# A decoder layer on one Trainium2 core: masked high query parts written by ScalarE, a bias product over 128 rows, and three moves

## The chip, the core and the metric

The kernel runs as one program on one core of a Trainium2 chip. The metric is the device time of one execution in microseconds. Inputs are drawn once; every execution does the same work. Engines are called TensorE (PE, its weight loads PEld), VectorE (DVE), ScalarE (ACT), GpSimd (POOL) and SyncE (SP).

## The reference

Batch 2, 256 tokens of width 256, 512 context tokens, 16 heads of 16. Three blocks, each followed by a layer norm; the last two are the ones that matter here:

```python
x = layernorm(x + attn(x))            # gated rotary similarity, no softmax
q, k, v = proj(x, Wq, bq), proj(ctx, Wk, bk), proj(ctx, Wv, bv)    # 16 heads
probs = softmax(where(attend, clip(q @ k.T / 4, -50, 50), -10000))
delta = clip(residual_scale, 0, 0.3) * ((probs @ v) @ Wo.T + bo)
x = layernorm(x + layernorm(delta) * ln_gamma + ln_beta)
g, u = (x @ gate_w.T) * gate_s, (x @ up_w.T) * up_s                # width 704
out = layernorm(x + ((silu(g) * u) @ down_w.T) * down_s)
```

## The kernel before

Everything lies in SBUF; tiles are 128 partitions by the free size. The work of each engine is one list in program order, written out by hand, and engines meet through semaphores. PSUM has 8 banks. `plan()` (L92 to L122) names every job of TensorE in order with its banks; `begin(job)` on TensorE waits until the jobs that had those banks before were read (`taken`), and `filled`/`full` tell the reader that a job is done.

Batch 0 goes first up to its scores: layer norm, the k/v products, the gate, x1 and its transposes, then q = x1 Wq (`q_proj`, L1128, two products of an fp32 matmul that runs as two instructions each). The score products, value products and feed-forward products are split: each operand is a high part in fp32r and a low remainder, and three products high-high, high-low, low-high are summed. For q, heads 0, 2, 4.. and 1, 3, 5.. are separated by a mask: `take_q` (L410, ScalarE) adds the bias and writes q_sb, `split_q_high` (L725, VectorE) writes the two masked high halves, `split_q_low` (L733, VectorE) the remainders. There are four such chunks, (b, c) with b the batch and c the half of the width.

Attention runs in 16 steps s for each batch, two steps make a unit w. `scores` (L1170) makes the transposed scores of one unit, in products over 32 rows each, four at a time; ScalarE makes one exponential of 128x1024 for each step (L533) and VectorE clips it (L869); `weigh` (L1203) multiplies by v. Steps of batch 0 alternate between two pairs of banks, those of batch 1 between three. Six weight buffers are in turn. Into this stream other jobs are laid: on TensorE by `side_jobs` (L70) after the weighings of a unit, on ScalarE and VectorE by `if b == .. and s == ..` behind the exponential or the clip of that step (L536 to L562, L870 to L924). ScalarE's list holds the copies of gate, up and down weights there: `down_weights(n)` (L470) writes the high part of three of six chunks, `down_negative(n)` (L474) its negative; POOL then adds the fp32 weights by an accumulating DMA (`low`, L354) and so gets the low part. POOL's queue also has the inverse roots of the layer norms (L335, L391), in order.

After both halves of the heads are turned (`turn_pv`, `normalise_heads`, `turn_heads`, VectorE) `out_proj` (L1216) multiplies by Wo. It begins with the bias: one_rows (2x128, ones) times bo_parts (2x256, the bias in two parts), which starts the accumulation. For batch 0 it is run for each tile of 128 tokens in the stream of batch 1 (jobs delta(0,0) and delta(0,1), bank 7), for batch 1 for both tiles at once, between up(0,0) and gate(0,1).

x2 of batch 0 is transposed (`transposes`, L1036, job x2t) as a side job of unit 6 of batch 1, after that unit's weighings; ScalarE reads it after the last exponential (`x2_high`), VectorE makes the low part (`x2_low`). Then gate, up and down products of batch 0, x2t of batch 1, and the same for batch 1, the last layer norm and the output.

```python
                if w % KT == 0:
                    pe.wait_ge(*taken("k", b, c))
                    pe.wait_ge(q_high_ready, DC * b + c + 1)
```

## Time and profile before

| | |
|---|---|
| median of 3 runs | 111.68 us (111.35 to 111.99) |
| profiled execution | 111.64 us, span 109.7 us |
| granted TensorE clock, mean | 0.997 |
| busy PE, DVE, ACT, POOL | 102.5, 88.8, 74.2, 26.2 us |
| instructions | 2260 |

The span runs from the first to the last instruction of the core; the execution's own time is 1.9 us longer. All times of the trace count from the span's start. Busy times are sums; an engine's row in a timeline merges consecutive instructions of one group, with its start, its length and how many there are. TensorE's ends are modelled, and rows of consecutive products overlap. What stands in brackets is idle time ahead of the first of a row, and what ended it.

### The profile page before, as it was taken

The numbers are of one execution on the slowest core, as the hardware profiler recorded it, in microseconds if no ns is written. First come the engines' busy times: TensorE is split into PE (matmuls) and PEld (weight loads), VectorE is DVE, ScalarE is ACT, GpSimd is POOL, SyncE is SP. The second block draws the span as 40 slices with busy tenths as digits, with TensorE's granted clock in tenths as the row PEclk, the third lists the DMA queues.
The fourth block names the chain that finished last, engine by engine and source line by source line (L and its number), as shares of the span: only waits on it lengthen the run. The fifth ranks groups of instructions, "written<-read, shape, count | busy, mean of one in ns | idle before, by whom it ended". The sixth has DMA issues, their size and how long they took to land. (4 is left out here: it accounts for less than half of the span.)

```text
span 109.7 us, 2260 instructions
## 1 busy us (share of the span) xinstructions
PE 102.5 (93%) x843; PEld 70.9 (65%) x843; DVE 88.8 (81%) x219; ACT 74.2 (68%) x112; POOL 26.2 (24%) x42
## 2 busy tenths in 40 slices
PE   6999999998999999999999999999999999999930
PEld 6846567756755654766544453453879998999820
DVE  0737995898888999999899999997978995637482
ACT  3233999949688988898888998999723422434620
POOL 4004943857208100640000035210302030200000
PEclk9999999999999999999999999999999999999998
DMA  3999999999931970079000000000095000020002
GB/s 88 274 277 345 282 412 409 311 307 231 226 56 34 205 152 0 0 149 185 6 0 0 6 0 0 0 0 6 3 179 108 6 0 0 0 96 0 6 0 96
DMA packets 8058, 12.22 MB, mean 111 GB/s; under 512 B 880, under 2 KB 5360, under 8 KB 8048
## 3 DMA queue, kind: packets, MB, share of 16 engines
q1 hardware_dynamic: 6336, 8.13, 23.1%
q0 software_dynamic: 1280, 3.80, 18.3%
q10 hardware_dynamic: 432, 0.15, 0.5%
q8 instruction: 7, 0.11, 0.4%
q14 instruction: 3, 0.02, 0.1%
HBM read 7.75 MB, written 0.52 MB: 75 GB/s over the span
## 5 line engine op out<-in xcount | busy, mean ns | idle before, releaser
L533 ACT ACTIVATE weights<-ps,mask_bias 128x1024 f32<-128x1024 f32 x32 | 33.7, 1112 | 5.4 <-PE ps L1184 5.4
L869 DVE TENSOR_SCALAR weights<-weights 128x1024 f32<-128x1024 f32 x32 | 21.5, 684 | 2.1 <-ACT weights L533 2.0
L1210 PE MATMUL ps<-weights,v_sb 128*17 128x256 f32 x256 | 17.5, 382 | 0.6 <-DVE weights L869 0.5
L1210 PEld LDWEIGHTS ps<-weights,v_sb 128*17 128x17 f32 x256 | 5.6, 96 | 10.2 <-issue 5.2
L335 POOL TENSOR_TENSOR rstd<-var_eps,power 128x2 f32<-128x2 f32 x6 | 5.0, 829 | 22.6 <-DVE var_eps L612 22.6
L1184 PE MATMUL ps<-q_high,k_high 32*128 32x512 f32 x64 | 9.0, 493 | 0.3 <-issue 0.3
L494 ACT ACTIVATE hidden_high<-silu 128x512 fp32r<-128x512 f32 x6 | 3.8, 632 | 8.1 <-DVE silu L941 5.7
L574 ACT ACTIVATE silu<-ps,col 128x256 f32<-128x256 f32 (+1 forms) x12 | 5.0, 466 | 6.0 <-PE ps L1048 6.0
L391 POOL TENSOR_TENSOR rstd<-var_eps,power 128x1 f32<-128x1 f32 x4 | 3.6, 894 | 19.7 <-DVE var_eps L817 15.3
L1088 PE MATMUL ps<-w_in_sb,z_t 128*128 128x512 f32 x16 | 7.9, 616 | 0.0
L1184 PEld LDWEIGHTS ps<-q_high,k_high 32*128 32x128 f32 x64 | 3.7, 181 | 6.1 <-issue 5.6
L1048 PE MATMUL ps<-x_high,gate_high 128*128 128x256 f32 x24 | 7.1, 297 | 0.4 <-DVE x_low L928 0.2
L1184 PE MATMUL ps<-q_high,k_low 32*128 32x512 f32 x64 | 7.4, 394 | 0.0
L1184 PE MATMUL ps<-q_low,k_high 32*128 32x512 f32 x64 | 7.3, 397 | 0.0
L344 POOL TENSOR_TENSOR crossed<-kv,sin 128x128 f32<-128x128 f32 x8 | 5.0, 646 | 9.5 <-DMA sin<-rope_sin 7.4
L1048 PE MATMUL ps<-x_low,gate_high 128*128 128x256 f32 x24 | 6.8, 282 | 0.0
L1048 PE MATMUL ps<-x_high,gate_low 128*128 128x256 f32 x24 | 6.8, 282 | 0.0
L1048 PE MATMUL ps<-down_high,hidden_high 128*128 128x256 f32 x20 | 5.9, 297 | 0.2 <-DVE hidden_high L950 0.2
L1048 PE MATMUL ps<-x_high,up_high 128*128 128x256 f32 x20 | 5.7, 283 | 0.0
L1048 PE MATMUL ps<-x_low,up_high 128*128 128x256 f32 x20 | 5.7, 283 | 0.0
L1048 PE MATMUL ps<-x_high,up_low 128*128 128x256 f32 x20 | 5.7, 283 | 0.0
L440 ACT ACTIVATE squares<-kv 128x256 bf16<-128x256 f32 x8 | 3.2, 407 | 3.6 <-DVE kv L665 3.6
(175 smaller groups left out, 261.6 us busy)
## 6 DMA issues: line engine op xcount, KB each, us to landing
ctx_sb<-ctx_t SPq DMA_DIRECT2D x2, 512.0 KB, 7.1
w_in_sb<-w_in SPq DMA_DIRECT2D x3, 256.0 KB, 3.5
gate_sb<-gate_t SPq DMA_DIRECT2D x1, 768.0 KB, 10.0
down_sb<-down_t SPq DMA_DIRECT2D x1, 768.0 KB, 17.8
gate_low<-gate_sb POOLq DMA_DIRECT2D x1, 768.0 KB, 7.3
down_low<-down_sb POOLq DMA_DIRECT2D x1, 768.0 KB, 5.8
row<-rows SPq DMA_DIRECT2D x1, 640.0 KB, 8.9
up_sb<-up_t SPq DMA_DIRECT2D x1, 640.0 KB, 12.4
```

Source lines behind the costliest of these rows:

```text
L335: nc.gpsimd.tensor_tensor(rstd[:, b, :], var_eps[:, b, :], power[:, 0:TT], ALU.pow).then_inc(rstd_ready, 1)
L344: last = nc.gpsimd.tensor_tensor(crossed[:, t, :, odd::2], kv[:, t, :, 1 - odd:ROT:2], sin[:, t, odd::2].unsqueeze(1).to_broadcast([P, 2, ...
L391: nc.gpsimd.tensor_tensor(rstd[:, b, t:t + 1], var_eps[:, b, t:t + 1], power[:, 0:1], ALU.pow).then_inc(rstd_ready, 1)
L440: nc.scalar.activation(squares[:, t, n, :], kv[:, t, n, :], ACT.Square, accum_out=norm_sq[:, b, t, n:n + 1]).then_inc(norms_ready[b], 1)
L494: nc.scalar.activation(hidden_hl[0][:, 2 * m:2 * m + 2], silu[:, n % 2], ACT.Copy).then_inc(hidden_high_ready, 1)
L533: nc.scalar.activation(weights[:, (e - 1) % NE], ps[:, k0:k0 + 2, :].rearrange("p a (h s) -> p (a h) s", h=2), ACT.Exp, scale=SCORE_SCALE, ...
L574: last = nc.scalar.activation(silu[rows, n % 2, i, :], ps[rows, bank("gate", b, m), S * i:S * (i + 1)], ACT.Silu, scale=col[rows, C_GS + f ...
L869: nc.vector.tensor_scalar(w, w, E_HIGH, E_LOW, ALU.min, ALU.max).then_inc(clipped, 1)
L1048: last = nc.tensor.matmul(dst, stationary(u, i), moving(w, i), start=(first and n == 0), stop=(end and n == len(terms) - 1))
L1088: last = nc.tensor.matmul(ps[:, bank("kv", b, t), :], z_t[:, i, P * n:P * (n + 1)], w_in_sb[:, i, D:3 * D], start=(i == 0), stop=(i == DC ...
L1184: ins = nc.tensor.matmul(ps[:, bank("scores", b, s) + r, :].rearrange("p (h s) -> p h s", h=2), k_hl[u][rows, c, keys], q_hl[v][rows, :, c ...
L1210: last = nc.tensor.matmul(ps[32 * j:32 * j + HD + 1, bank("pv", b, c), S * half:S * (half + 1)], v_sb[:, b * KT + kt, (2 * c + half) * HG ...
```

## The change

Six edits:

- q_high of the chunks (0,0) and (1,1) is written by ScalarE from PSUM (`take_q_high`: the mask as scale, the masked bias as bias), ahead of `take_q` of the same chunk; VectorE writes only the low parts of these. The masked bias is made once by two small VectorE instructions in `constants`. q_high_ready becomes a semaphore for each chunk.
- The first half of q_proj(0,1) goes ahead of the first scores (it stood after first_v(2)), and its bank 5 is waited for there.
- The bias operands have 128 partitions, the last 126 of bo_parts zero (POOL writes them at the start). For batch 1 the bias product runs over 128 rows. For batch 0 it stays at 2 rows, but one product of 512 columns with tile 0 covers both tiles.
- x2t of batch 0 goes ahead of the two weighings of the same unit (unit 14 of 16, counted from 0).
- down_weights(0) moves from step 13 to step 7 of batch 0, down_negative(0) from step 5 of batch 1 to step 13 of batch 0, down_weights(1) from step 7 of batch 1 to behind the last exponential, down_negative(1) from there to behind silus(0,0).
- The accumulating DMA of the down weights is split in two of 384 KB; the first stands on POOL's queue ahead of the inverse roots of batch 0, the second where the whole was. TensorE waits for the first before the first down products, for the second before the next ones.

```diff
 WARM_UP = 8
+X2T_UNIT = 2 * UNITS - 2
...
                 5: [(("q", 1, 0), 4), (("v", 1, 2), 6)], 6: [(("q", 1, 1), 5)]}.get(w, [])
-    return {6: [(("x2t", 0), 2)]}.get(w, [])
+    return []
...
-    jobs += scores_of(0)
-    jobs += [(("v", 0, 2), [4]), (("q", 0, 1), [5])]
+    jobs += [(("q", 0, 1), [5])] + scores_of(0)
+    jobs += [(("v", 0, 2), [4])]
...
             jobs += [(("delta", 0, u - UNITS - 1), [7])]
+        if u == X2T_UNIT:
+            jobs += [(("x2t", 0), [2])]
...
         q_sb = sb("q_sb", [P, DC, S])
+        bq_half = sb("bq_half", [P, 2, DC])
         w_gated = sb("w_gated", [P, DC, D])
-        one_rows = sb("one_rows", [2, P], F32R)
+        one_rows = sb("one_rows", [P, P], F32R)
...
         first_std = sb("first_std", [P, TT])
-        bo_high, bo_parts = (sb(name, [2, D], F32R) for name in ("bo_high", "bo_parts"))
+        bo_high, bo_parts = sb("bo_high", [2, D], F32R), sb("bo_parts", [P, D], F32R)
...
         k_high_ready = sem("k_high_ready")
-        q_high_ready = sem("q_high_ready")
+        q_high_ready = [[sem(f"q_high_ready{b}{c}") for c in range(DC)] for b in range(B)]
+        bias_halves = sem("bias_halves")
...
         up_high_ready, up_low_ready = sem("up_high_ready"), sem("up_low_ready")
-        down_low_ready = sem("down_low_ready")
+        down_low_ready = [sem(f"down_low_ready{n}") for n in range(FC // DOWN_RUN)]
...
             nc.gpsimd.memset(one_rows[:].bitcast(F32), 1.0)
+            nc.gpsimd.memset(bo_parts[:].bitcast(F32), 0.0)
...
                                         ALU.mult).then_inc(pair_ready[b], 1)
+            def low_down(n):
+                run = slice(DOWN_RUN * n, DOWN_RUN * (n + 1))
+                pool.wait_ge(down_negated, n + 1)
+                nc.gpsimd.dma_start(down_hl[1][:, run], down_sb[:, run],
+                                    accum_op=ALU.add).then_inc(down_low_ready[n], 16)
...
             x1_shifted(1)
+            low_down(0)
...
                     inverse_root_of(0, t)
-            pool.wait_ge(down_negated, FC // DOWN_RUN)
-            low(down_hl, down_sb[:], down_low_ready)
+            low_down(1)
...
+            def take_q_high(b, c):
+                act.wait_ge(*filled("q", b, c))
+                act.wait_ge(bias_halves, 1)
+                if b > 0:
+                    act.wait_ge(*filled("scores", b - 1, 2 * KT * (c + 1) - 1))
+                for half in range(2):
+                    ins = nc.scalar.activation(q_hl[0][:, half, c, :], ps[:, bank("q", b, c), 0:S], ACT.Identity,
+                                               scale=col[:, C_HALF + half:C_HALF + half + 1],
+                                               bias=bq_half[:, half, c:c + 1])
+                ins.then_inc(q_high_ready[b][c], 1)
...
             gate_high(1)
+            take_q_high(0, 0)
...
                         up_high(1)
+                        down_weights(0)
...
                         take_q(1, 0)
-                        down_weights(0)
+                        down_negative(0)
                     if b == 0 and s == 15:
+                        take_q_high(1, 1)
                         take_q(1, 1)
-                    if b == 1 and s == 5:
-                        down_negative(0)
-                    if b == 1 and s == 7:
-                        down_weights(1)
...
             nc.scalar.preload_act_table(ACT.Silu)
-            down_negative(1)
+            down_weights(1)
...
                     last.then_inc(tail_silu, 1)
-            for m in range(FC // 2):
+            silus(0, 0)
+            down_negative(1)
+            hidden_high(0, 0)
+            for m in range(1, FC // 2):
...
                                         ALU.max, ALU.min).then_inc(res_ready, 1)
+                for half in range(2):
+                    last = nc.vector.tensor_scalar(bq_half[:, half, :], col[:, C_BQ:C_BQ + DC],
+                                                   col[:, C_HALF + half:C_HALF + half + 1], None, ALU.mult)
+                last.then_inc(bias_halves, 1)
...
                                                   col[:, C_HALF + half:C_HALF + half + 1], None, ALU.mult)
-                ins.then_inc(q_high_ready, 1)
+                ins.then_inc(q_high_ready[b][c], 1)
             def split_q_low(b, c):
-                dve.wait_ge(q_high_ready, DC * b + c + 1)
+                dve.wait_ge(q_high_ready[b][c], 1)
+                dve.wait_ge(*taken("q", b, c))
...
                 dve.wait_ge(bo_high_ready, 1)
+                dve.wait_ge(ones_ready, 1)
...
                                              col[0:2, C_PART:C_PART + 1], None, ALU.mult))
-                nc.vector.scalar_tensor_tensor(out=bo_parts[:], in0=bo_high[:], scalar=col[0:2, C_PART + 1:C_PART + 2],
+                nc.vector.scalar_tensor_tensor(out=bo_parts[0:2], in0=bo_high[:], scalar=col[0:2, C_PART + 1:C_PART + 2],
...
             cosine_terms(1, 1)
-            split_q_high(0, 0)
...
                     if b == 0 and s == 15:
-                        split_q_high(1, 1)
...
                     pe.wait_ge(*taken("k", b, c))
-                    pe.wait_ge(q_high_ready, DC * b + c + 1)
+                    pe.wait_ge(q_high_ready[b][c], 1)
...
                 pe.wait_ge(bo_parts_ready, 1)
-                n = len(tiles)
-                nc.tensor.matmul(ps[:, bank(*job), D * tiles[0]:D * (tiles[-1] + 1)].rearrange("p (t d) -> p t d", t=n),
-                                 one_rows[:], bo_parts[:].unsqueeze(1).to_broadcast([2, n, D]), start=True, stop=False)
+                if tiles[0] == 0:
+                    rows = slice(0, P if b > 0 else 2)
+                    nc.tensor.matmul(ps[:, bank(*job), :].rearrange("p (t d) -> p t d", t=TT), one_rows[rows, :],
+                                     bo_parts[rows].unsqueeze(1).to_broadcast([P if b > 0 else 2, TT, D]), start=True,
+                                     stop=False, skip_group_check=True)
...
                         last = nc.tensor.matmul(ps[:, bank(*job), D * t:D * (t + 1)], ctx_out_t[:, i, P * t:P * (t + 1)],
-                                                wo_sb[:, i, :], start=False, stop=(t == tiles[-1] and i == DC - 1))
+                                                wo_sb[:, i, :], start=False, stop=(t == tiles[-1] and i == DC - 1),
+                                                skip_group_check=True)
                 last.then_inc(*full(*job))
-            side = {"x2t": lambda b: transposes(("x2t", b), x2, x2_ready[b], 2),
-                    "x1t": lambda b: transposes(("x1t", b), x1, x1_ready[b], 2),
+            side = {"x1t": lambda b: transposes(("x1t", b), x1, x1_ready[b], 2),
...
                     out_proj(0, ("delta", 0, u - UNITS - 1), [u - UNITS - 1])
+                if u == X2T_UNIT:
+                    transposes(("x2t", 0), x2, x2_ready[0], 2)
...
                     side[job[0]](*job[1:])
+            q_proj(0, 1, [0])
...
             first_v(2)
-            q_proj(0, 1, [0])
...
             inner("up", up_hl, 0, 2)
-            pe.wait_ge(down_low_ready, 16)
+            pe.wait_ge(down_low_ready[0], 16)
...
             down(0, 1, first_chunks)
+            pe.wait_ge(down_low_ready[1], 16)
```

## Rows read from the trace of the kernel before

**Rows 1.** page, busy us by engine, share of the span and instructions

```profile
PE 102.5 (93%) x843; PEld 70.9 (65%) x843; DVE 88.8 (81%) x219; ACT 74.2 (68%) x112; POOL 26.2 (24%) x42
```

**Rows 2.** busy by stretch: length, then PE, PEld, DVE, ACT, POOL, clock

```profile
28.44:59.00 30.56, 30.35 (x308) 18.59 (x308) 28.64 (x65) 26.55 (x33) 5.78 (x6) 1.00 0.43 83
58.80:67.17 8.37, 8.10 (x90) 4.21 (x94) 8.02 (x22) 7.71 (x8) 1.56 (x3) 1.00 0.01 2
```

**Rows 3.** timeline: start us, us, engine, line, op; 67 to 75

```profile
67.17 8.40 ACT L533 ACTIVATE weights<-ps,mask_bias 128x1024 f32<-128x1024 f32 x8 [0.35 <-PE ps L1184]
...
74.50 0.66 PE L1041 MATMUL ps<-ident,x2b 128*128 128x128 f32 x4
```

**Rows 4.** timeline, TensorE, 25 to 30

```profile
25.05 1.89 PE L1097 MATMUL ps<-z_t,w_in_sb 128*128 128x256 f32 x8
...
27.23 0.51 PE L1184 MATMUL ps<-q_high,k_high 32*128 32x512 f32 x4 [0.28 <-issue]
...
30.10 0.59 PE L1133 MATMUL ps<-x_t,wq_sb 128*128 128x256 f32 x2
```

**Rows 5.** timeline, ScalarE and VectorE, 25 to 29

```profile
25.40 0.46 ACT L414 ACTIVATE q_sb<-ps,col 128x256 f32<-128x256 f32 x1
...
25.89 0.97 DVE L730 TENSOR_SCALAR q_high<-q_sb,col 128x256 fp32r<-128x256 f32 x2 [0.28 <-ACT q_sb L414]
...
26.90 0.88 DVE L736 SCALAR_TENSOR_TENSOR q_low<-q_sb,col,q_high 128x256 fp32r<-128x256 f32 x2
...
28.44 2.12 ACT L533 ACTIVATE weights<-ps,mask_bias 128x1024 f32<-128x1024 f32 x2 [1.05 <-PE ps L1184]
```

**Rows 6.** one line's instructions: ns min/median/max, first and last start

```profile
L432 ACT ACTIVATE z_t<-ps,col x1: 565/565/565, 15.9 to 15.9; 128x256 f32<-128x256 f32 x1
...
L414 ACT ACTIVATE q_sb<-ps,col x4: 459/472/476, 25.4 to 55.4; 128x256 f32<-128x256 f32 x4
...
L730 DVE TENSOR_SCALAR q_high<-q_sb,col x8: 335/343/977, 25.9 to 57.1; 128x256 fp32r<-128x256 f32 x8
```

**Rows 7.** the exponential at 42.90, groups by line, DMA issues

```profile
42.90 2.12 ACT L533 ACTIVATE weights<-ps,mask_bias 128x1024 f32<-128x1024 f32 x2 [0.50 <-PE ps L1184]
...
L473 ACT ACTIVATE down_high<-down_sb 128x768 fp32r<-128x768 f32 x2 | 1.7, 840 | 0.0
...
down_low<-down_sb POOLq DMA_DIRECT2D x1, 768.0 KB, 5.8
```

**Rows 8.** timeline, 56 to 60

```profile
56.30 2.12 ACT L533 ACTIVATE weights<-ps,mask_bias 128x1024 f32<-128x1024 f32 x2 [0.43 <-PE ps L1184]
...
57.83 0.50 PE L1184 MATMUL ps<-q_high,k_high 32*128 32x512 f32 x4
...
58.24 0.69 DVE L869 TENSOR_SCALAR weights<-weights 128x1024 f32<-128x1024 f32 x1
...
58.84 4.13 ACT L533 ACTIVATE weights<-ps,mask_bias 128x1024 f32<-128x1024 f32 x4 [0.42 <-PE ps L1184]
...
60.01 0.18 PEld L1184 LDWEIGHTS ps<-q_high,k_high 32*128 32x128 f32 x2 [0.20 <-ACT weights L533]
```

**Rows 9.** timeline, TensorE, bias and output products, last gate product

```profile
63.81 0.38 PE L1221 MATMUL ps<-bo_parts,one_rows 2*128 2x256 f32 x1
...
64.12 1.13 PE L1226 MATMUL ps<-wo_sb,ctx_out_t 128*128 128x256 f32 x4
...
79.85 0.28 PE L1048 MATMUL ps<-x_low,up_high 128*128 128x256 f32 x1
...
79.97 0.28 PE L1048 MATMUL ps<-x_high,up_low 128*128 128x256 f32 x1
...
80.18 0.49 PE L1221 MATMUL ps<-bo_parts,one_rows 2*128 2x512 f32 x1
...
80.60 1.59 PEld L1226 LDWEIGHTS ps<-wo_sb,ctx_out_t 128*128 128x128 f32 x8 [0.24 <-DVE ctx_out_t L808]
...
92.36 0.38 PE L1048 MATMUL ps<-x_high,gate_high 128*128 128x256 f32 x1 [0.23 <-DVE x_low L928]
```

## The prediction

> **What bounds the kernel now.** I read first the busy line: TensorE busy 93%, VectorE 81%, ScalarE 68% [rows 1]. That is an average over stages, so next come the busy times by stretch [rows 2]. From 28.44 to 59.00 TensorE is busy 30.35 of 30.56 us: it works through a fixed order without a hole, and ScalarE, busy 26.55, waits for it. From 58.80 to 67.17 TensorE has 8.10 of 8.37. Its granted clock is 1.00 in both, the 2.4 GHz level, so the clock is no term here. What follows is another matter: eight exponentials of 8.40 us run back to back from 67.17 [rows 3]. So three things can move the end: a later or earlier start of the exponentials at 28.4, TensorE's own instructions up to 67.2, and TensorE's stream in the feed-forward part behind 77. ScalarE's time alone counts only from 67.17 to 75.6, and the change takes nothing away there.
>
> The profiled execution took 111.64 us around a span of 109.7, 1.9 outside it. The median of the runs shown is 111.68, so a shift of the span is added to 111.64.
>
> **Part 1, the first scores.** TensorE ends aq(1) at 25.05 + 1.89 = 26.94 and stands 0.28 until the scores at 27.23, which wait for VectorE's two masked writes (25.89 to 26.86) [rows 4, 5]. After the change ScalarE writes both from PSUM and q_sb third. No row shows this form; the nearest have scale and bias as columns (565 ns) or bias only (459 to 476 ns) [rows 6]. Consecutive ScalarE rows overlap by about 0.1 (take_q ran from 25.40 for 0.46; two exponentials of 1.11 take 2.12), so I take 0.47 each, bounds 0.36 and 0.57. The masked halves are then ready at 25.40 + 2 x 0.47 = 26.34, q_sb at about 26.8. The scores could start at 26.94, but the change also puts half of q_proj(0,1) ahead of them: two instructions, which before filled 30.10 to 30.69; the eight of aq(1), of the same form, took 1.89, so 0.235 each [rows 4]. It waits for q_sb's bank (26.8, just in time) and gives 26.94 + 0.47 + 0.1 = 27.5 for the scores, 0.25 later than 27.23. q_low is 0.88 after q_sb [rows 5], 27.7, and only the third group of these scores needs it. At 30.10 little is won in exchange: scores(1) also waits for the second exponential, which ends at 28.44 + 2.12 = 30.56 [rows 5], and this end moves along. **Term +0.25**; bounds -0.28 (the whole wait goes) and +0.6 (q_sb is third in the queue and TensorE waits for it). Since TensorE has no hole up to 59, all of it arrives there.
>
> **Part 2, the copies of the down weights.** The first copy goes from step 13 to step 7, its negative from batch 1 to step 13, where it takes the place of the copy. At step 7 ScalarE gets 0.84 more (0.74 with the overlap) against an idle time of 0.50 before the exponential at 42.90 [rows 7]: that exponential is 0.25 late, less by what TensorE is late already. The next exponentials found ScalarE idle too, so what is left of it is covered there. Term 0, bounds 0 and +0.15. The two copies removed from batch 1 (each 0.84) stood before exponentials that waited for TensorE, so they give nothing. The second pair lands behind the last exponential, where one copy already stood; its negative, behind the first silu, fills a wait for VectorE's gating. On POOL's queue the first half's accumulate now waits ahead of the inverse roots, from step 13 on, and POOL, busy 24% [rows 1], has nothing else queued between the shift of x1 and the roots of batch 1's first steps: covered. The accumulate of 768 KB took 5.8 us [rows 7], half of it should take less. It is issued at about 80.6, and before the down product needs it TensorE still has eight output products (1.6 us) and 54 gate, up and first down products at 0.12 each [rows 9], so until about 88.7: 2 us spare. Without this cover the down product would stop; bound +0.3, taken 0. The new zeroing on POOL and two tiny multiplies at the start hide behind the first loads.
>
> **Part 3, q_high(1,1) at step 15.** ScalarE would be free at 56.30 - 0.43 = 55.87 [rows 8]. It now has 0.94 more, and q arrives 0.25 late: the exponential of step 0 of batch 1 starts near 57.0, ends near 58.1 instead of 57.4. The second half of the scores at 57.83 (58.08 shifted) needs the bank it frees. That is just met: **+0.05**, bounds 0 and +0.45. VectorE is rid of two writes of 343 ns [rows 6], but its clip at 58.24 waits for the late exponential, so the clip ends at 58.8 instead of 58.93. The relief of VectorE thus arrives as 0.13 only, and the next scores hang on the exponential begun at 58.84, not on VectorE [rows 8]. Term 0, bounds -0.4 and 0.
>
> **Part 4, the bias product.** Two rows of weights and 256 columns hold TensorE from 63.81 to 64.12, 0.31; 512 columns hold it from 80.18 to 80.60, 0.42 [rows 9]. So 256 columns are 0.11 and the rest, 0.20, is the changeover from a product over 2 rows to one over 128. In batch 0 one product of 512 columns replaces two of 256: +0.11 at the first tile, and 0.31 gone at the second, of which I give back 0.06 for the changeover from the scores: **-0.14**, bounds -0.20 and 0. The Trainium skill (TensorEngine Tiling (Array Packing), Key Properties) says that a change of tiling mode drains TensorE, while staying in a mode does not. By it the changeover at the second tile is paid with the bias or without, part 4's term in batch 0 is 0, and the sum is 111.6 instead of 111.5. The wait for VectorE's centring ahead of 63.81 stays, at worst at its old time, since VectorE is 0.13 ahead there. In batch 1 the product runs over 128 rows between others over 128: both changeovers go. The stream before it ends at 79.97 + 0.12 = 80.09 (0.12 is the spacing from 79.85 to 79.97); with 0.21 for 512 columns the output products start at 80.30 instead of 80.60: **-0.30**, bounds -0.42 and 0 (if the turned heads, not the bias, set 80.60, as the trace's releaser has it [rows 9]). I take the bias, because the first of these products needs only the first half of the heads, ready long before, and 0.42 - 0.31 fits the columns exactly. Later TensorE waits 0.23 for x_low at 92.36 [rows 9]; that chain begins at x2's transposes, which follow in TensorE's order, so it comes earlier too.
>
> **Part 5, x2's transposes** go ahead of two weighings. ScalarE reads their result behind the last exponential, at 67.17 + 8.40 = 75.57, while they ended at 74.50 + 0.66 = 75.16 [rows 3]: nothing waits. Term 0, bounds -0.1 and +0.1.
>
> Sum: 0.25 + 0.05 - 0.14 - 0.30 = -0.14; 111.64 - 0.14 = **111.5**.
>
> **The rivals.** (a) Faster: the first scores are not delayed (TensorE takes the two q products inside the 0.28 hole and the drain it has there anyway: -0.1 instead of +0.25), and VectorE's relief reaches the heads and the output products at 61 (-0.3). Sum -0.8, 110.9. For it speak the hole ahead of 27.23 and that the clip at 58.24 came 0.8 after its exponential had ended; against it, that the scores at 60.01 waited for ScalarE [rows 8].
> (b) Slower: ScalarE becomes what the scores wait for. If the two masked writes take 0.57 each without overlap, q_sb is ready at 27.0, the scores start at 27.7 (+0.5), and at step 15 the exponential of batch 1 ends at 58.7 instead of 57.4, holding the second half of the scores (+0.35); with 0.1 at step 7 and -0.30 at the bias the sum is +0.65, 112.3. It decides once the exponential of step 0 ends behind 58.2. The 565 ns speak for the size [rows 6], the idle 0.43 and 0.50 against. The Trainium skill (ScalarE: Activation LUTs, Rules for kernel authors) has the same in general: multiplies and adds belong on VectorE. The trace agrees in the price, a median of 343 ns on VectorE against 565 ns on ScalarE [rows 6].
> (c) Nothing: all edits lie beside the bound, or the bias product gains nothing because the heads set 80.60: 111.6 to 111.8.
>
> **Numbers.** A measurement here tells 0.5%, 0.56 us, from no change. My forecast 0.55 (own range 111.1 to 111.9), (a) 0.20, (b) 0.16, (c) 0.09. Range 110.9 to 112.3: it reaches both rivals' values and leaves out their halves beyond. Faster: (a) and a little of the forecast, 0.22; slower: (b) and a little, 0.17; within 0.5%: 0.61.
>
> **What would show it.** Right: the first scores near 27.5 and the first exponential near 28.7; no wait in TensorE up to 59; exponentials of step 0 of batch 1 near 57.0; the eight-exponential run starting within 0.2 of 67.17; output products of batch 1 0.2 behind their bias product. Wrong: the first exponential at or before 28.4, a run of exponentials starting before 66.7 (VectorE's relief counted), TensorE waiting for ScalarE near 58 or 27 (b), or for the second half of the down weights near 89.

## The result, and the profile after

The changed kernel took 110.80 us (110.53 to 111.10, six runs), the one before 111.69 (111.35 to 112.03, six runs, beside it): ratio 0.9909 [0.9884, 0.9933], **0.9% or 0.89 us faster**. The forecast was 111.5 and "no change", range 110.9 to 112.3: wrong, and the result is below the range by 0.1. Run again later (d1_after), in twelve runs, it took 111.13 against 111.72, ratio 0.9948 [0.9918, 0.9978]. Four more kernels of this study whose traces agree with the changed one within 0.1 us (c2, e6, e7, e9) have 0.9937 to 0.9955, so the first six runs stand alone at the low end, and the change is worth 0.5 to 0.7 us rather than 0.9. The profiled executions have spans of 108.8 and 109.7. Some executions of every kernel are slow, over 1.5% longer than the fastest: the ratios leave them out, the medians do not, and the profile of e8_q10_scalar is of one, so that only its differences between marks are used.

From the page of the changed kernel, its busy line and the group of exponentials:

```profile
PE 101.4 (93%) x842; PEld 70.1 (64%) x842; DVE 87.6 (81%) x217; ACT 75.7 (70%) x116; POOL 27.5 (25%) x44
...
L555 ACT ACTIVATE weights<-ps,mask_bias 128x1024 f32<-128x1024 f32 x32 | 33.6, 1114 | 4.3 <-PE ps L1211 4.3
```

Against [rows 1] ScalarE has 1.5 us more, VectorE 1.2 less and TensorE 1.1 less. Totals don't tell where the 0.97 between the two spans went, so the starts are followed along the span. First the timeline where the first scores begin (against [rows 4, 5]):

```profile
25.01 1.89 PE L1124 MATMUL ps<-z_t,w_in_sb 128*128 128x256 f32 x8
...
25.36 1.01 ACT L434 ACTIVATE q_high<-ps,bq_half,col 128x256 fp32r<-128x256 f32 x2
26.25 0.47 ACT L425 ACTIVATE q_sb<-ps,col 128x256 f32<-128x256 f32 x1
...
26.78 0.30 PEld L1160 LDWEIGHTS ps<-x_t,wq_sb 128*128 128x128 f32 x2 [0.28 <-ACT q_sb L425]
...
26.83 0.88 DVE L764 SCALAR_TENSOR_TENSOR q_low<-q_sb,col,q_high 128x256 fp32r<-128x256 f32 x2 [1.27 <-ACT q_sb L425]
...
27.41 0.50 PE L1211 MATMUL ps<-q_high,k_high 32*128 32x512 f32 x4
...
27.98 0.41 PE L1211 MATMUL ps<-q_low,k_high 32*128 32x512 f32 x4
...
28.48 1.11 ACT L555 ACTIVATE weights<-ps,mask_bias 128x1024 f32<-128x1024 f32 x1 [0.22 <-PE ps L1211]
```

The scores start at 27.41, 0.18 later than before, and the first exponential at 28.48, only 0.04 later. In the kernel before, the third group of these scores had to wait for q_low, and so had its weight load:

```profile
27.83 0.19 PEld L1184 LDWEIGHTS ps<-q_low,k_high 32*128 32x128 f32 x4 [0.30 <-DVE q_low L736]
```

All four of ScalarE's masked writes, each with its own duration (against [rows 6]):

```profile
L434 ACT ACTIVATE q_high<-ps,bq_half,col x4: 551/557/567, 25.4 to 55.9; 128x256 fp32r<-128x256 f32 x4
```

Then the stretch where batch 1 begins (against [rows 8, 9, 3]):

```profile
56.71 3.27 ACT L555 ACTIVATE weights<-ps,mask_bias 128x1024 f32<-128x1024 f32 x3
...
57.86 0.69 DVE L897 TENSOR_SCALAR weights<-weights 128x1024 f32<-128x1024 f32 x1
...
60.03 0.50 PE L1211 MATMUL ps<-q_high,k_high 32*128 32x512 f32 x2 [0.20 <-ACT weights L555]
...
60.61 0.40 PE L1249 MATMUL ps<-bo_parts,one_rows 2*128 2x512 f32 x1
...
63.55 0.40 PE L1211 MATMUL ps<-q_low,k_high 32*128 32x512 f32 x4
...
63.88 1.13 PE L1255 MATMUL ps<-wo_sb,ctx_out_t 128*128 128x256 f32 x4
...
63.99 2.12 ACT L555 ACTIVATE weights<-ps,mask_bias 128x1024 f32<-128x1024 f32 x2 [1.00 <-PE ps L1211]
...
66.58 0.68 DVE L897 TENSOR_SCALAR weights<-weights 128x1024 f32<-128x1024 f32 x1
...
66.93 4.16 ACT L555 ACTIVATE weights<-ps,mask_bias 128x1024 f32<-128x1024 f32 x4 [0.83 <-PE ps L1211]
```

The exponential of step 0 of batch 1 is 0.41 later than before (56.71, 56.30), yet its clip is 0.38 earlier (57.86, 58.24). The run of exponentials begins 0.24 earlier (66.93, 67.17), and the second output products stand 0.24 earlier (63.88, 64.12). Last the bias product of batch 1 (against [rows 9]):

```profile
79.67 0.39 PE L1249 MATMUL ps<-bo_parts,one_rows 128*128 128x512 f32 x1
...
79.91 1.93 PE L1255 MATMUL ps<-wo_sb,ctx_out_t 128*128 128x256 f32 x8
...
80.27 1.16 PEld L1255 LDWEIGHTS ps<-wo_sb,ctx_out_t 128*128 128x128 f32 x6 [0.18 <-DVE ctx_out_t L836]
80.35 0.89 POOL L363 DMA_DIRECT2D down_low<-down_sb  x1 [8.99 <-ACT down_low L497]
...
81.49 0.47 PE L1075 MATMUL ps<-x_high,gate_high 128*128 128x256 f32 x1
```

From bias to output products it is 0.24 now and was 0.42. Two output products run before TensorE waits, 0.18, for the second half of the heads.

**How the profiles are compared.** Between executions the initial loads move everything by -0.48 to +1.87 us. So each start is counted from that execution's first product of q_proj, and the tables give its difference to the kernel before. A second profile of the kernel before (b1_before) stood within 0.02 of the first at every mark, a second of the changed kernel (d1_after) within 0.04. Between different kernels the marks scatter more: e7 and c2 stand 0.06 later than the changed kernel, and a2 0.09 earlier than the one before, from the first exponential on, ahead of any instruction that sets them apart from it. Marks are the exponentials by number (0 is the first, 16 is step 0 of batch 1, 31 the last), then three stretches: from the first gate product to gate(0,1), which holds the bias product; on to the first gate product of batch 1; on to the end of VectorE's list. For the kernel before these three are 5.09, 10.11 and 17.33 us.

| kernel | 0 | 16 | 18 | 24 | 26 | 31 | to gate(0,1) | to batch 1 | to the end |
|---|---|---|---|---|---|---|---|---|---|
| b1_before | +.01 | +.01 | 0 | +.01 | +.01 | +.02 | 5.10 | 10.11 | 17.35 |
| changed | +.08 | +.45 | +.06 | -.20 | -.31 | -.32 | 4.69 | 9.94 | 17.29 |
| d1_after | +.09 | +.45 | +.08 | -.16 | -.30 | -.30 | 4.68 | 9.94 | 17.27 |
| e1_bias2 | +.08 | +.44 | +.07 | -.19 | -.30 | -.31 | 5.03 | 9.94 | 17.30 |
| e2_bias_per_tile | +.08 | +.51 | +.14 | -.04 | -.18 | -.24 | 4.68 | 9.94 | 17.25 |
| e3_q11_vector | +.09 | +.08 | +.07 | -.18 | +.09 | +.09 | 4.68 | 10.00 | 17.26 |
| e5_start_back | +.01 | +.37 | 0 | -.26 | -.37 | -.38 | 4.69 | 9.94 | 17.31 |
| a1_q11_scalar | 0 | +.42 | +.04 | -.14 | -.28 | -.34 | 5.04 | 9.94 | 17.27 |
| a2_bias128_alone | -.09 | -.05 | -.07 | -.07 | -.06 | -.06 | 4.68 | 9.95 | 17.28 |
| e6_down_back | +.09 | +.44 | +.06 | -.18 | -.31 | -.31 | 4.69 | 9.95 | 17.26 |
| e7_x2t_back | +.14 | +.51 | +.12 | -.12 | -.26 | -.25 | 4.68 | 9.94 | 17.25 |
| e4_qhalf_back | -.02 | +.33 | -.04 | -.28 | -.41 | -.41 | 4.69 | 10.00 | 17.27 |
| e8_q10_scalar | +.09 | +.79 | +.49 | +.24 | +.12 | +.12 | 4.68 | 10.00 | 17.27 |
| e9_low_half | +.08 | +.45 | +.06 | -.18 | -.31 | -.31 | 4.69 | 9.94 | 17.26 |
| b2_pad16 | 0 | +.01 | -.01 | 0 | +.02 | 0 | 5.06 | 9.95 | 17.24 |
| b3_pad16 | 0 | +.02 | 0 | +.01 | +.03 | +.02 | 5.03 | 9.94 | 17.25 |
| c2_after_pad | +.14 | +.48 | +.10 | -.16 | -.27 | -.28 | 4.68 | 9.90 | 17.31 |

For the changed kernel: -0.32 up to the last exponential, 4.69 - 5.09 = -0.40, 9.94 - 10.11 = -0.17, 17.29 - 17.33 = -0.04, and -0.04 before the first q product: -0.97, the difference of the two spans.

### The profile page after: what moved, and what is told of

Same layout as the page of the kernel before. It is cut to its first block and busy times, and to the rows that moved or that the text cites. A ratio compares the mean times of both kernels' runs of the same rounds, so it can differ in the third digit from the quotient of the medians.

```text
span 108.8 us, 2270 instructions
## 1 busy us (share of the span) xinstructions
PE 101.4 (93%) x842; PEld 70.1 (64%) x842; DVE 87.6 (81%) x217; ACT 75.7 (70%) x116; POOL 27.5 (25%) x44
## 5 line engine op out<-in xcount | busy, mean ns | idle before, releaser
L1075 PE MATMUL ps<-down_low,hidden_high 128*128 128x256 f32 x20 | 5.6, 280 | 0.0
L1075 PE MATMUL ps<-down_high,hidden_low 128*128 128x256 f32 x20 | 5.6, 280 | 0.0
```

Source lines behind the costliest of these rows:

```text
L1075: last = nc.tensor.matmul(dst, stationary(u, i), moving(w, i), start=(first and n == 0), stop=(end and n == len(terms) - 1))
```

## The experiments

Each ran in twelve timed executions beside the kernel before.

| kernel | median us | ratio to before |
|---|---|---|
| e1_bias2 | 111.52 | 0.9974 [0.9949, 0.9998] |
| e2_bias_per_tile | 111.15 | 0.9935 [0.9905, 0.9964] |
| e3_q11_vector | 111.67 | 0.9992 [0.9966, 1.0018] |
| e5_start_back | 111.07 | 0.9929 [0.9904, 0.9953] |
| b1_before | 111.67 | 0.9993 [0.9969, 1.0017] |
| a1_q11_scalar | 111.26 | 0.9966 [0.9939, 0.9993] |
| a2_bias128_alone | 111.53 | 0.9969 [0.9938, 1.0000] |
| e6_down_back | 110.97 | 0.9937 [0.9910, 0.9965] |
| b2_pad16 | 111.56 | 1.0012 [0.9981, 1.0043] |
| c2_after_pad | 111.00 | 0.9942 [0.9910, 0.9973] |
| e4_qhalf_back | 110.73 | 0.9926 [0.9901, 0.9950] |
| e7_x2t_back | 110.99 | 0.9955 [0.9924, 0.9986] |
| d1_after | 111.13 | 0.9948 [0.9918, 0.9978] |
| b3_pad16 | 111.37 | 0.9982 [0.9951, 1.0014] |
| e8_q10_scalar | 111.74 | 0.9990 [0.9962, 1.0019] |
| e9_low_half | 111.17 | 0.9953 [0.9926, 0.9980] |

The intervals are some 0.3 us wide to each side, so single terms are read from the traces and the times only have to agree with their sum.

**e3_q11_vector: q_high(1,1) back on VectorE.**

```diff
                     if b == 0 and s == 15:
-                        take_q_high(1, 1)
                         take_q(1, 1)
...
                     if b == 0 and s == 15:
+                        split_q_high(1, 1)
                         split_q_low(1, 1)
```

> The changed kernel, with the masked high part of chunk (1,1) on VectorE again. Theory: VectorE's clips from step 0 of batch 1 on come 0.38 later, as before the change; the output products of tile 0 then wait for the heads again (61.0 to 61.1 instead of 60.94), and the exponential of step 10 starts 0.1 to 0.2 later than 68.97; time 110.9 to 111.1. Rival (ScalarE's time counts): with 0.9 us less on ScalarE at step 15 the exponentials of steps 2 and later start earlier than 58.86 and the time falls below 110.8.

The whole gain of the attention stage goes: the last exponential stands at +0.09 instead of -0.32. Up to exponential 24 it keeps pace (-0.18 against -0.20); it loses 0.27 between 24 and 26. Its timeline, of VectorE, TensorE and ScalarE, says where:

```profile
67.02 0.69 DVE L896 TENSOR_SCALAR weights<-weights 128x1024 f32<-128x1024 f32 x1
...
67.86 0.63 PE L1237 MATMUL ps<-weights,v_sb 128*17 128x256 f32 x8 [0.34 <-DVE weights L896]
...
69.42 1.11 ACT L555 ACTIVATE weights<-ps,mask_bias 128x1024 f32<-128x1024 f32 x1 [0.30 <-PE ps L1211]
```

The clip of step 6 starts at 67.02 (66.58 in the changed kernel), the weighing that needs it waits 0.34, the next scores follow it in TensorE's order, and ScalarE's run is broken by 0.30. **VectorE, not ScalarE, sets TensorE's pace there.** The expectation had the right engine but the wrong place and size: the output products of tile 0 did not wait for the heads again (60.98 against 60.94), and exponential 26 came 0.40 later than in the changed kernel, not 0.1 to 0.2. Its time is 111.67, where 110.9 to 111.1 was expected.

**e1_bias2: the bias product of batch 1 over two rows again.**

```diff
-                    rows = slice(0, P if b > 0 else 2)
+                    rows = slice(0, 2)
```

> The changed kernel, with batch 1's bias product over 2 rows again. Theory: the product over 128 rows gives 0.40 of the 0.9 us, because the first output products no longer wait out the changeover and overlap VectorE's last turn of the heads. Then up to the bias all stays as in the changed kernel (gate product of batch 0 at 76.8), the first output product starts near 80.2 instead of 79.9, gate(0,1) near 81.9 instead of 81.5, and the time is about 111.2. Rival: the heads set the output products either way; then gate(0,1) stays within 0.1 of 81.5 and the time at 110.8. Second rival, my forecast's price: 0.30.

Only the stretch to gate(0,1) changes: 5.03 against 4.69, 0.34, between the 0.40 expected and the 0.30 of the forecast.

```profile
79.75 0.49 PE L1249 MATMUL ps<-bo_parts,one_rows 2*128 2x512 f32 x1
...
80.17 1.99 PE L1255 MATMUL ps<-wo_sb,ctx_out_t 128*128 128x256 f32 x8
```

Two rows hold TensorE 0.42 again, although nothing in the row of the output products says that heads were waited for.

**e2_bias_per_tile: two bias products of 256 columns in batch 0, as before.**

```diff
-                if tiles[0] == 0:
-                    rows = slice(0, P if b > 0 else 2)
-                    nc.tensor.matmul(ps[:, bank(*job), :].rearrange("p (t d) -> p t d", t=TT), one_rows[rows, :],
...
+                n = len(tiles)
+                rows = slice(0, P if b > 0 else 2)
+                nc.tensor.matmul(ps[:, bank(*job), D * tiles[0]:D * (tiles[-1] + 1)].rearrange("p (t d) -> p t d", t=n),
```

> The changed kernel, with one bias product for each tile of batch 0 again (batch 1 over 128 rows as changed). Theory: the product at tile 1 costs 0.24 us on TensorE between the scores at 63.0 and the output products, so the exponential of step 8 of batch 1 starts near 67.2 instead of 66.9, and the run of eight exponentials ends 0.25 later or less; time 111.0. Rival: the gain at this exponential came from ScalarE's two copies that were taken out of batch 1; then it stays at 66.9.

From exponential 18 to 31 it gains -0.24 - 0.14 = -0.38, as the changed kernel does (-0.32 - 0.06). The 0.06 to 0.08 by which it stands later at the marks is there at exponential 18 already, ahead of both bias products. At exponential 24 it stands 0.16 later than the changed kernel, where 0.25 was expected, and most of that is taken up again by 31. Its first gate product comes another 0.08 late, 2.79 behind the last exponential against 2.71; a1, which has the same two bias products, has 2.70, so that is not their doing and its cause is open. Its rows at the second tile:

```profile
63.90 0.41 PE L1211 MATMUL ps<-q_low,k_high 32*128 32x512 f32 x4
64.13 0.27 PE L1249 MATMUL ps<-bo_parts,one_rows 2*128 2x256 f32 x1
64.33 1.13 PE L1256 MATMUL ps<-wo_sb,ctx_out_t 128*128 128x256 f32 x4
```

and the group of the scores that stood ahead of this bias in the kernel before, with the clip of step 6 there:

```profile
63.54 0.40 PE L1184 MATMUL ps<-q_low,k_high 32*128 32x512 f32 x4
...
66.94 0.68 DVE L869 TENSOR_SCALAR weights<-weights 128x1024 f32<-128x1024 f32 x1
```

From that group to the output products it took 64.12 - 63.54 = 0.58 before, 64.33 - 63.90 = 0.43 here, and 63.88 - 63.55 = 0.33 with one bias product for both tiles. So 0.15 came with the relief of VectorE (the bank was centred earlier) and 0.10 with the merge; e3, merged but without the relief, shows the merge's 0.10 taken back by the clip two steps on.

**a1_q11_scalar and a2_bias128_alone: one part alone.** Both are the changed kernel with these undone: the start, the copies, x2's transposes, the merged bias product of batch 0, and the other of the two parts that gained. The accumulate stays in two DMAs, both at the old place. a1 keeps q_high(1,1) on ScalarE and has the bias of batch 1 over two rows, a2 keeps the bias of batch 1 over 128 rows and has q_high(1,1) on VectorE.

```diff
what remains of the change, a1:
                     if b == 0 and s == 15:
+                        take_q_high(1, 1)
                         take_q(1, 1)
a2:
+                rows = slice(0, P if b > 0 else 2)
```

> The kernel before with only the masked high part of chunk (1,1) on ScalarE (all product orders, bias products and copies as before; the accumulate of the down weights in two DMAs). Theory: VectorE's clips from step 0 of batch 1 on come 0.35 earlier, but without the merged bias TensorE loses the second tile's bias product, so the last exponential comes 0.25 to 0.35 earlier than before and the time is 111.4. Rival: ScalarE needs the places of the down copies free; with the two copies back in batch 1 the exponentials of steps 6 and 8 are held and less than 0.1 arrives.

> The kernel before with only batch 1's bias product over 128 rows (and the accumulate of the down weights in two DMAs). Theory: all up to the first gate product as before, then 0.34 less up to gate(0,1), and the end 0.34 earlier: 111.35. Rival: without VectorE's relief the heads set the start of the output products and it gives under 0.15.

a1 has -0.34 at the last exponential (-0.38 counted from exponential 18) and 5.04 in the stretch of the bias: the relief alone brings the whole gain of the attention stage, the merge adds nothing that can be told from the scatter. a2 has no gain in the exponentials and 4.68 in that stretch: the two parts are independent. The times agree with one part each: 0.9966 and 0.9969 are 0.38 and 0.35 us below before.

**e5_start_back and e4_qhalf_back: the start.** e5 undoes both edits of the start (q_high(0,0) back on VectorE, half of q_proj(0,1) back behind first_v(2)), e4 only the second.

```diff
both:
-            q_proj(0, 1, [0])
             scores(0, 0)
             first_v(2)
+            q_proj(0, 1, [0])
e5 also:
-            take_q_high(0, 0)
...
+            split_q_high(0, 0)
             split_q_low(0, 0)
```

> The changed kernel, with the first scores as before: high part of chunk (0,0) on VectorE, the half of q_proj(0,1) behind first_v. Theory: the two edits cancel, since the half product filled the wait for the masked parts; the first exponential starts within 0.05 of 28.48 and the time stays at 110.8. Rival: the start gives some of the 0.9 us; then all exponentials come later by over 0.1.

> The changed kernel, with the half of q_proj(0,1) behind first_v again, and the high part of chunk (0,0) still on ScalarE. Theory: the scores of step 0 start as soon as aq(1) is done, near 26.95, and wait only for q_low in their third group; the first exponential starts 0.1 to 0.15 earlier than in the changed kernel, all later ones too, and the time is 110.7. Rival: VectorE's q_low sets the first exponential and nothing moves, as the low part waits for q_sb, which is written third.

The first exponential is at +0.01 and -0.02, the last at -0.38 and -0.41, against +0.08 and -0.32. So the start costs 0.07 as changed; e5's expectation, that its two edits cancel within 0.05, just missed. With ScalarE's writes alone it would give 0.03, which is less than the scatter. The reason is in e4's rows:

```profile
26.39 0.51 PE L1211 MATMUL ps<-q_high,k_high 32*128 32x512 f32 x4
...
27.33 0.19 PEld L1211 LDWEIGHTS ps<-q_low,k_high 32*128 32x128 f32 x4 [0.63 <-DVE q_low L764]
...
27.93 2.12 ACT L555 ACTIVATE weights<-ps,mask_bias 128x1024 f32<-128x1024 f32 x2
```

The first scores begin with no wait behind aq(1), but their third group waits 0.63 for q_low, and that sets the exponential. e4 is the fastest version of this study, 110.73 us; its trace is 0.09 ahead of the changed kernel's at the last exponential, but the intervals (0.9926 [0.9901, 0.9950]; changed 0.9909 and 0.9948) don't separate the two.

**e6_down_back and e7_x2t_back: the down weights' copies and the first half of the transfer, and x2's transposes, each back where they were.** In e6 the transfer stays in two DMAs, both issued where the whole was; b2 and b3 below have it in one, and their last stretch is no longer for it (17.24, 17.25).

```diff
e6, its core:
-                        down_weights(0)
...
-                        down_negative(0)
+                        down_weights(0)
...
+                    if b == 1 and s == 5:
+                        down_negative(0)
+                    if b == 1 and s == 7:
+                        down_weights(1)
e7:
-    return []
+    return {6: [(("x2t", 0), 2)]}.get(w, [])
...
-                if u == X2T_UNIT:
-                    transposes(("x2t", 0), x2, x2_ready[0], 2)
```

> The changed kernel with the down weights' copies and the accumulate's place on POOL's queue as before (copies at steps 13 of batch 0, 5 and 7 of batch 1, and behind the last exponential). Theory: ScalarE had room at all of these; the copy at step 7 of batch 1 ends at 66.9, just when the exponential of step 8 can start (66.93), so nothing moves by over 0.05 and the time stays at 110.8. Rival: with TensorE earlier ScalarE has become the bound there and the exponentials from step 8 on come 0.1 or more later.

> The changed kernel, with x2's transposes behind the weighings of unit 14 again. Theory: nothing moves at the first gate product (76.8) by over 0.03, since ScalarE reads them behind the last exponential; time 110.8. Rival: a changeover of TensorE less ahead of the last weighings gave up to 0.1.

e6 equals the changed kernel at every mark of the table. The copy at step 7 does delay exponential 8 (+0.21 in the changed kernel, +0.09 in e6), but exponential 10 stands at +0.09 in it: taken up within two steps. e7 is 0.06 later from its first exponential on, ahead of what it undoes; between 26 and 31, where its edit lies, it moves by 0.01. Both parts are worth nothing.

**e9_low_half and e8_q10_scalar: more relief for VectorE.** e9 writes only one half of q_low(1,1) and leaves the other out, 0.40 less for VectorE (0.48 for one write, 0.88 for the two); e8 moves q_high(1,0) to ScalarE at step 13 too.

```diff
e9:
-                for half in range(2):
+                for half in range(1 if (b, c) == (1, 1) else 2):
                     ins = nc.vector.scalar_tensor_tensor(out=q_hl[1]
e8:
+                        take_q_high(1, 0)
                         take_q(1, 0)
...
-                        split_q_high(1, 0)
```

> The changed kernel without the low part of chunk (1,1) for one of the two head groups: VectorE has 0.44 us less right ahead of the clip of step 0 of batch 1. Theory: nothing moves, because that clip now starts when its exponential on ScalarE has ended (57.86 against 57.83); VectorE's relief was cut from 0.60 to 0.38 by ScalarE. Rival: VectorE's own work is still what counts there; then clips and the run of eight exponentials come up to 0.4 earlier.

> The changed kernel, with the masked high part of chunk (1,0) on ScalarE too (step 13). Theory: relief of VectorE counts only where TensorE waits for it, from step 0 to step 10 of batch 1; at step 13 of batch 0 VectorE is ahead, so nothing is won, and ScalarE's 0.9 us more holds the exponential of step 14 by 0.4 us, which TensorE's order absorbs: within 0.1 of the changed kernel. Rival: relief counts anywhere; then the run of eight exponentials ends 0.2 or more earlier.

e9 moves nothing. Its rows:

```profile
57.31 3.27 ACT L555 ACTIVATE weights<-ps,mask_bias 128x1024 f32<-128x1024 f32 x3
...
58.46 0.69 DVE L897 TENSOR_SCALAR weights<-weights 128x1024 f32<-128x1024 f32 x1 [0.45 <-ACT weights L555]
```

The first exponential of the row ends at 57.31 + 1.11 = 58.42 and the clip waits for it, 0.45. So with the relief of this change the clip is bound by ScalarE, and more relief has nowhere to go. e8 is 0.43 worse from exponential 18 on and loses all of the gain in the attention stage: the last exponential at +0.12, the time 0.9990. The expectation, within 0.1 of the changed kernel, was wrong.

```profile
53.70 1.02 ACT L434 ACTIVATE q_high<-ps,bq_half,col 128x256 fp32r<-128x256 f32 x2
...
57.70 1.04 ACT L434 ACTIVATE q_high<-ps,bq_half,col 128x256 fp32r<-128x256 f32 x2
...
57.88 0.18 PEld L1211 LDWEIGHTS ps<-q_high,k_high 32*128 32x128 f32 x2 [0.45 <-ACT weights L555]
```

With 1.02 at 53.70 in ScalarE's list as well, TensorE waits 0.45 for an exponential, and the one of step 0 comes 0.34 later (+0.79 against +0.45). The same move is worth -0.34 to -0.41 at step 15 and +0.44 at step 13.

**b1_before, b2_pad16, b3_pad16, c2_after_pad: an unused tile.** The stretch between gate(0,1) and batch 1 fell from 10.11 to between 9.90 and 10.00 in every variant of the changed kernel, whatever was undone; a second profile of the kernel before (b1) has 10.11 again, against its expectation. What they shared was the new tile bq_half, 16 bytes on each partition, ahead of the weights' tiles. b2 and b3 (the same kernel, measured twice) are the kernel before with 16 unused bytes there, c2 is the changed kernel with 16 more.

```diff
b2, b3:
         q_sb = sb("q_sb", [P, DC, S])
+        pad = sb("pad", [P, 4])
c2:
         bq_half = sb("bq_half", [P, 2, DC])
+        pad = sb("pad", [P, 4])
```

> The kernel before, unchanged, profiled again. The products of the feed-forward part stood 0.120 us apart in its profile and 0.117 to 0.118 in those of the changed kernel and its variants, which makes 0.2 to 0.3 of the 0.97 us between the two spans. Theory: that is one execution against another, and this profile has 0.117 to 0.118 too, with a span near 109.4. Rival: something in the change makes these products faster; then it is 0.120 again.

> The kernel before, with one unused tile of 16 bytes for each partition declared behind q_sb, and nothing else. The feed-forward products stood 0.120 us apart in both profiles of the kernel before, and 0.117 to 0.118 in all seven of the changed kernel and its variants, those with nearly all of the change taken back too. What these share is the small tile bq_half (16 bytes for each partition, which moves all later tiles by as much), the two small VectorE instructions and the accumulate in two DMAs. Theory: the place of the tiles in SBUF does it; then the products are 0.117 to 0.118 apart here too, gate(0,1) to the first gate product of batch 1 takes 9.94 instead of 10.11, and the time falls by 0.2 to 0.3, to 111.4. Rival: it is one of the other two; then 0.120 and 111.7.

> The kernel before with the unused tile of 16 bytes, a second time. In its first profile the feed-forward products stood 0.117 us apart and the part behind the first gate product was 0.28 shorter, but the timed ratio was 1.0012 (0.9981 to 1.0043). Theory: the spacing is real and shows in the timed runs as 0.2 to 0.3 us: ratio 0.9975. Rival: it is seen in profiled executions only; ratio 1.000, and then the timed gain of the change comes from its other terms.

> The changed kernel, with another unused tile of 16 bytes for each partition behind bq_half, so that later tiles lie 32 bytes further than before the change instead of 16. Theory, if place matters by 16 against 32 bytes: the products are 0.120 apart again and the time is 111.0 to 111.1. Rival (any other cause, or a place that matters in another way): 0.117 to 0.118 and 110.8.

> The changed kernel again, beside the others of this call. It gives the time against which the best variant is held, and a second profile: if the ledger is right, the run of eight exponentials again ends 0.32 earlier than before the change counted from q's first product, the output products again take 0.34 less, and the feed-forward products are again 0.117 apart.

Groups by line from 92.4 to 100, of the kernel before and of b2, the last figures being busy us and mean ns of one:

```profile
L1048 PE MATMUL ps<-x_high,up_high 128*128 128x256 f32 x9 | 2.5, 283 | 0.0
```

```profile
L1049 PE MATMUL ps<-x_high,up_high 128*128 128x256 f32 x10 | 2.8, 279 | 0.0
```

The mean distance from the start of one gate or up product to the next is 0.120 us in both profiles of before and 0.117 in b2 and b3, with no other difference; the stretch is 9.95 and 9.94. c2, with 32 bytes, stays fast (9.90), so 16 alone is not the point. d1_after has all three gains of the ledger again: the last exponential at -0.30, 4.68, and 0.117.

In the timed runs the pad can't be seen: 1.0012 and 0.9982, where 0.9975 was expected. The other ratios say the same. Take each trace from its first q product to its end against the kernel before, and divide by 111.7: in 15 of 16 measurements (all but the first six runs of the changed kernel) the timed ratio is higher than this, by 0.3 us in the mean, and for eight of them the trace's value lies below the interval of the timed ratio, for three only just. Without the 0.27 of the spacing all 15 lie inside. So the timed gain shows the other terms and not the spacing; whether most executions lack it, or the loads ahead of the first q product, which this count leaves out, take it back, is open.

## Why the prediction was wrong, part by part

| term | forecast | measured |
|---|---|---|
| part 1, first scores | +0.25 | +0.08 |
| part 2, down weights' copies | 0 | 0 |
| part 3, ScalarE's delay at step 15 | +0.05 | 0 at the end |
| part 3, VectorE's relief | 0 | -0.34 to -0.41 |
| part 4, one bias product for both tiles of batch 0 | -0.14 | 0 |
| part 4, bias over 128 rows in batch 1 | -0.30 | -0.34 |
| part 5, x2's transposes | 0 | 0 |
| not foreseen: spacing of the feed-forward products | none | -0.27 |

The measured terms sum to +0.08 - 0.40 - 0.34 - 0.27 = -0.93, with the -0.04 ahead of the first q product the -0.97 of the spans. (The relief is -0.34 in a1 alone, -0.41 between e3 and the changed kernel, and -0.40 in this sum.) (The last row is the rest of the three stretches; b2 and b3 have -0.03 to -0.06, -0.16 to -0.17 and -0.08 to -0.09 in them.)

**The step that failed is part 3's "the relief of VectorE thus arrives as 0.13 only, and the next scores hang on the exponential begun at 58.84, not on VectorE".** Of the next scores it is true: TensorE waits 0.20 for the exponential in both kernels (60.01 [rows 8], 60.03), and exponential 22 did not come earlier, 63.99 after the change and 63.97 before:

```profile
63.97 2.12 ACT L533 ACTIVATE weights<-ps,mask_bias 128x1024 f32<-128x1024 f32 x2 [0.27 <-PE ps L1184]
```

The conclusion, a term of 0, is not. It stopped the reckoning at the scores after 60, where ScalarE is the later of the two, and did not follow VectorE's list on to where VectorE is the later. There were signs of it in the profile of before: VectorE is busy 8.02 of 8.37 us from 58.80 to 67.17 [rows 2], and its clip of step 6 at 66.94 stood right ahead of a run of exponentials that followed without a hole. Two waits of TensorE hang on this list: the bank for the bias at 63.81 (0.15 of the gain, by e2's rows), and the weighing of step 6 at 67. e3 takes the relief away and shows the second wait and the loss; a1 adds the relief alone and has nearly the whole gain. Also its size was off: ScalarE's delay there is 0.41, not 0.7, because q did not arrive 0.25 late and from ScalarE's start on q at 55.44 the exponential followed after 1.27 (0.91 for the two masked writes, 0.36 for q_sb, overlaps taken off); so the clip came 0.38 earlier, not 0.13. The sign that was to show this rival, a run of exponentials starting before 66.7, did not come either: the run starts at 66.93, and the wait that counts holds its third exponential, not its first.

**Part 1** had the right mechanism and the wrong size. The scores were forecast at 27.5 and started at 27.41. But their third group already waited in the kernel before, where q_low ended at 26.90 + 0.88 = 27.78 [rows 5]; it ends at 27.71 after the change. A later start of the first two groups costs little as long as the third waits for something else, and that wait, 0.30 of its weight load at 27.83, is gone after the change: the two q products fill it. The forecast charged the delay of the first two groups in full. ScalarE's price was right: a write with scale and bias took 557 ns and the next started 0.45 behind it (25.36, 25.81, 26.25), against 0.47 taken.

**Part 4, batch 0**: the split of 0.31 into 0.11 for columns and 0.20 for a changeover that vanishes was wrong. At the first tile the bias product of 512 columns holds TensorE 60.94 - 60.61 = 0.33. At the second tile one of 256 columns held it 0.31 before [rows 9], where it stood behind a wait for VectorE, but 0.20 in e2, where VectorE was ahead. Leaving it out gave 0.10 on TensorE, and the end kept nothing of it, since VectorE's clip was the next to wait for. The Trainium skill (TensorEngine Tiling (Array Packing), Key Properties) says that a change of tiling mode drains TensorE. By that rule, which made this term 0, the changeover from the scores is paid with the bias or without, and the trace agrees: from the last group of scores to the output products it is 0.33 without a bias and 0.43 with one, and these 0.10 are no more than the 0.11 that the forecast itself took for 256 columns.

**Part 4, batch 1** held, in its mechanism and nearly in its size. The first two output products need only the first half of the heads; the wait for the second half, 0.18, is what is left. In e1 the stretch is 0.34 longer. That "0.42 - 0.31 fits the columns exactly" was no argument, since the 0.31 stood behind a wait and e2 has 0.20 for the same product.

**Rival (a)**, 110.9, is near in its number and in neither mechanism quite: first scores not delayed (+0.08 in place of its -0.1) and a relief of VectorE that arrives (-0.38, it had -0.3, but by the heads and the output products at 61, not by the clips at 67). That its sum of -0.8 comes so close is in part luck: it holds a -0.14 for batch 0 that measured 0, and lacks the spacing. **Rival (b)** did not come, yet e8 shows it real: moved at step 13 too, the writes make ScalarE what TensorE waits for, 0.45. The Trainium skill (ScalarE: Activation LUTs, Rules for kernel authors) puts multiplies and adds on VectorE; the trace agrees in the price, 557 ns against 343 [rows 6] for a write, and e3 against the changed kernel shows that the dearer engine was the better place at step 15.

**The range** ended at 110.9 and had to reach 110.8. That it missed by just 0.1 is chance: by the later ratios, 0.5 to 0.7 us, the time would be 111.0 to 111.2 and inside, with the relief overlooked all the same. Without the spacing, which the timed runs don't show, the ledger gives 0.93 - 0.27 = 0.66 us, ratio 0.994, and that lies where the later ratios do.

## What to carry to other kernels

Where three engines take turns, follow the relieved engine's own list of work to the next place where it is the last to arrive, several steps on; that another engine sets the first wait behind the edit says nothing of those. Moving work to an engine where it costs 1.6 times as much can pay, at the step where the other engine is the later one, and only as far as the receiving engine stays ahead (here a gain of 0.34 to 0.41 us at step 15, and a loss of 0.44 at step 13). And an undo of each part is more telling than the whole: three parts of this change (the merged bias product, the moved copies, x2's transposes) were worth nothing, and the start cost 0.07. Last, a term of a few tenths that stands in every trace need not be in the timed runs: set the sums of the traces against all the timed ratios before it is counted.

## What the runs showed of the hardware that was not expected

A shift of the tiles behind it by 16 bytes on each partition changed the spacing of 256-column products from 0.120 to 0.117 us, in two profiles of each, with instructions and data otherwise the same; with 32 bytes it was 0.117 to 0.118. Why the spacing depends on the placement is not settled, and the 0.2 to 0.3 us that it makes in the span do not show in the timed runs. A product over two rows between products over 128 cost 0.34 us more than the same product padded with zeros to 128 rows, though it reads a sixty-fourth of the data.
